# Two Swin blocks in strips: function tables called ahead on one element, and another order of the prologue

### What does this kernel compute?

```python
# x: (32, 56, 56, 96); two blocks, L0 with 4 heads, L1 with 12; windows of 7x7, shifted by 3
def block(x, L):
    h = windows(roll(layernorm(x) * g1 + b1, (-3, -3)))       # 49 tokens each
    q, k, v = split(h @ qkv_w + qkv_b)
    a = softmax(q * scale @ k.T + rel_bias + shift_mask)      # Exp
    x = x + roll(unwindow(a @ v @ proj_w + proj_b), (3, 3))
    m = gelu((layernorm(x) * g2 + b2) @ fc1_w + fc1_b)        # exact Gelu, 384 wide
    if L == 0:
        m = layernorm(m) * g3 + b3
    return x + m @ fc2_w + fc2_b
y = block(block(x, 0), 1)
```

### What does the change do?

ScalarE calls Gelu on a single element ahead of the first Gelu of an iteration, and Exp on a single element ahead of the first block's first Exp, in every iteration. In the prologue the first strip's transfer is issued ahead of the weights, the tables' transfers only after all weights have landed; memsets of `kM` and `vM` and the table's first half go to GpSimd; VectorE takes the first strip's statistics ahead of the second half of the table; TensorE waits for one step less.

```diff
         @block.scalar
-            for dst, src in tables:
-                act.dma_start(dst, src).then_inc(s_tables, 16)
+            act.wait_ge(s_const, NCONST)
+            act.dma_start(t_in, d["tab"]).then_inc(s_tables[0], 16)
+            for v, (dst, src) in enumerate(masks):
+                act.dma_start(dst, src).then_inc(s_tables[v], 16)
...
             act.wait_ge(s_w, NW)
+            act.wait_ge(s_table, 1)
+
+            def table_ahead(x, n):
+                if not x.known or x.i > 0:
+                    act.wait_ge(s_spark[n], x.count(1, 0))
+                act.activation(spark[n][:, :], ones[0:1, 0:1], {"Exp": ACT.Exp, "Gelu": ACT.Gelu}[n]).then_inc(s_spark[n], 1)
...
                 turned(s4, "A1")
+                table_ahead(Strip(i, 0), "Gelu")
                 gelu(s6, 1, 0)
...
                 seed(s4, 1, 2)
+                table_ahead(Strip(i, 0), "Exp")
                 exps(s2, 0, 0)
...
         @block.sync
-            for dst, src in loads:
-                sp.dma_start(dst, src).then_inc(s_const, 16)
...
+            load(Strip(0, 0), ahead=True)
+            for dst, src in loads:
+                sp.dma_start(dst, src).then_inc(s_const, 16)
...
         @block.tensor
-            pe.wait_ge(s_w, NW)
+            pe.wait_ge(s_w, NW - 1)
...
         @block.vector
-                dve.memset(kM[L][:, :, :], 0.0).then_inc(s_memset, 1)
-                dve.memset(vM[L][:, :, :, :, :], 0.0).then_inc(s_memset, 1)
...
-            dve.wait_ge(s_tables, NTABLES)
-            for v in (0, 1):
-                half = slice(v * NT, (v + 1) * NT)
-                done(dve.tensor_tensor(table[:, half], table[:, half], t_in, ALU.add))
...
+            stats(Strip(0, 0), "A0", ahead=True)
+            dve.wait_ge(s_tables[0], 32)
+            dve.wait_ge(s_tables[1], 16)
+            done(dve.tensor_tensor(table[:, NT:2 * NT], table[:, NT:2 * NT], t_in, ALU.add))
+            dve.wait_ge(s_table, 1)
             iterate(dve, body)
...
         @block.gpsimd
+            for L in (0, 1):
+                pool.memset(kM[L][:, :, :], 0.0).then_inc(s_memset, 1)
+                pool.memset(vM[L][:, :, :, :, :], 0.0).then_inc(s_memset, 1)
+            pool.wait_ge(s_tables[0], 32)
+            pool.tensor_tensor(table[:, 0:NT], table[:, 0:NT], t_in, ALU.add).then_inc(s_table, 1)
```

More of the change, by code:

```diff
@@ L140, in swin_program @@
         gate = sb("gate", [1, 1])
+        spark = {"Exp": sb("spark_exp", [1, 1]), "Gelu": sb("spark_gelu", [1, 1])}
         minus_half = sb("minus_half", [PT, PAIRS])
@@ L174, in swin_program @@
         s_const = sem("s_const")
-        s_tables = sem("s_tables")
+        s_tables = [sem(f"s_tables{v}") for v in (0, 1)]
+        s_table = sem("s_table")
         s_memset = sem("s_memset")
@@ L200, in swin_program @@
         s_s = pairsem("s_s")
+        s_spark = {n: sem("s_spark_" + n) for n in ("Exp", "Gelu")}
         s_ready = sem("s_ready")
@@ L267, in unit_buffer @@
             return u + L * UNITS[0]
-        tables = [(t_in, d["tab"])] + [(table[:, v * NT:(v + 1) * NT], d["mask"][:, v * NT:(v + 1) * NT]) for v in (0, 1)]
+        masks = [(table[:, v * NT:(v + 1) * NT], d["mask"][:, v * NT:(v + 1) * NT]) for v in (0, 1)]
         loads = [(ident[:, :], d["ident"])]
@@ L273, in swin_program @@
                       (rows[L][:, :], d[f"rows{L}"]), (wproj[L][:, :], d[f"wproj{L}"])]
-        NCONST, NTABLES = 16 * len(loads), 16 * len(tables)
+        NCONST = 16 * len(loads)
         NMEMSET, NW_BROW, NW = 13 + len(O_BANKS), 4, 27
@@ L299, in strip_of, with load @@
                 return tensor[bass.ds(x.i - x.off if x.off else x.i, 1), :, :].rearrange("a p c -> (a p) c")
-            def load(x):
-                if x.exists(ns):
+            def load(x, ahead=False):
+                if x.exists(ns) and (ahead or not x.known or x.i > x.off):
                     src = strip_of(x, d["x"])
@@ L810, in _ @@
             for L in (0, 1):
-                dve.tensor_copy(bfc2[L][:, :], ps[5 + L][0:PT, 0:C])
-            dve.wait_ge(s_tables, NTABLES)
-            for v in (0, 1):
-                half = slice(v * NT, (v + 1) * NT)
-                done(dve.tensor_tensor(table[:, half], table[:, half], t_in, ALU.add))
+                ins = dve.tensor_copy(bfc2[L][:, :], ps[5 + L][0:PT, 0:C])
+            done(ins, wait=False)
             dve.wait_ge(s_brow, 32)
@@ L822, in _, with stats @@
                 done(dve.tensor_copy(xqT_high[L][C:C + 1, :], xnT[L][C:C + 1, :]))
-            assert step[0] == NW
-            def stats(x, n):
-                if not x.exists(ns):
+            def stats(x, n, ahead=False):
+                if not x.exists(ns) or n == "A0" and x.known and x.i == x.off and not ahead:
                     return
@@ L964, in body @@
                 third_stats(s3)
+            stats(Strip(0, 0), "A0", ahead=True)
[3 more added lines that the diff above has]
+            dve.wait_ge(s_table, 1)
+            assert step[0] == NW
             iterate(dve, body)
```

### Where does the old version spend its time?

The page is one execution under the profiler, slowest core; times in us unless marked ns, Lnnn a source line. Parts: engine busy times, 40 slices in busy tenths (PEclk is TensorE's granted clock), DMA queues, the critical chain, the costliest instruction groups (busy, mean ns, idle before and its releaser), DMA issues.

```text
span 6766.4 us, 288144 instructions
## 1 busy us (share of the span) xinstructions
PE 6490.4 (96%) x97836; PEld 5930.6 (88%) x97836; DVE 5373.0 (79%) x19245; ACT 5582.5 (83%) x11780; POOL 4507.8 (67%) x4612
## 2 busy tenths in 40 slices
PE   6999999999999999999999999999999999999999
PEld 5988888888888888888888888888888888888888
DVE  5878787878888888888888888888888888888786
ACT  4888888888888888888888888888888888888887
POOL 3666666666666666666666666666666666666665
PEclk8999999999999999999999999999999999999998
DMA  2111111111111111111111111111111111111111
GB/s 62 52 48 48 49 48 49 48 49 47 49 47 49 47 49 48 49 48 49 48 49 48 49 48 49 48 50 47 50 47 50 47 49 47 49 48 48 48 48 36
DMA packets 604535, 327.88 MB, mean 48 GB/s; under 512 B 449917, under 2 KB 603903, under 8 KB 604095
## 3 DMA queue, kind: packets, MB, share of 16 engines
q1 hardware_dynamic: 603992, 322.32, 18.2%
q10 hardware_dynamic: 486, 4.82, 0.2%
HBM read 82.89 MB, written 38.54 MB: 18 GB/s over the span
## 4 chain that ended last, share of the span: by engine, by line
PE 95%; ACT 3%; issue 1%; DVE 1%; SPq 0%; DMA 0%; POOL 0%; ACTq 0%; DVEq 0%; POOLq 0%
PE ps L402 21%; PE ps L553 16%; PE ps L499 12%; PE ps L466 9%; PE ps L417 9%; PE ps L420 7%; PE ps L418 7%; PE ps L445 6%; PE ps L523 6%; ACT hid L705 2%; PE ps L560 2%; SPq L294 0%; ACTq L635 0%; DMA wproj<-in_wproj 0%; PE ps L396 0%
## 5 line engine op out<-in xcount | busy, mean ns | idle before, releaser
L975 POOL TENSOR_TENSOR rstdA<-var_epsA,minus_half 98x4 f32<-98x4 f32 x512 | 519.1, 1014 | 1646.4 <-DVE var_epsA L843 1646.3
L874 DVE TENSOR_TENSOR shifted<-ps,negmax 113x392 f32<-113x392 f32 x2048 | 1160.9, 567 | 213.0 <-DVE negmax L870 0.5
L870 DVE TENSOR_REDUCE negmax<-ps 113x8 f32<-113x392 f32 x2048 | 1143.5, 558 | 200.3 <-PE ps L466 200.3
L688 ACT ACTIVATE probsT<-ps 98x392 f32<-98x392 f32 x2048 | 959.2, 494 | 341.7 <-PE ps L402 341.1
L681 ACT ACTIVATE probs<-shifted 113x392 f32<-113x392 f32 x2048 | 1048.8, 524 | 124.1 <-DVE shifted L874 120.5
L402 PE MATMUL ps<-ident,probs 113*98 113x113 f32 x8192 | 1075.4, 264 | 9.1 <-ACT probs L681 6.2
L673 ACT ACTIVATE ps<-table 113x392 f32 (+1 forms) x2048 | 937.5, 493 | 8.7 <-DVE x_mid L897 2.6
L499 PEld LDWEIGHTS ps<-vM,probsT 98*49 98x49 f32 x32768 | 816.3, 125 | 137.3 <-issue 73.7
L499 PE MATMUL ps<-vM,probsT 98*49 98x18 f32 (+1 forms) x32768 | 899.5, 202 | 0.1
L402 PEld LDWEIGHTS ps<-ident,probs 113*98 113x98 f32 x8192 | 824.3, 129 | 48.0 <-ACT probs L681 12.1
L705 ACT ACTIVATE hid<-ps,bfc 128x392 f32<-128x392 f32 x1536 | 793.9, 600 | 12.0 <-PE ps L420 8.8
(11 more groups left out here) (104 smaller groups left out, 15405.9 us busy)
## 6 DMA issues: line engine op xcount, KB each, us to landing
kM<-kT SPq DMA_DIRECT2D x512, 85.8 KB
vM<-vA SPq DMA_DIRECT2D x1024, 41.3 KB
vM<-vA SPq DMA_DIRECT2D x1024, 38.3 KB
x_in<-in_x SPq DMA_DIRECT2D x256, 147.0 KB
x_again<-in_x SPq DMA_DIRECT2D x256, 147.0 KB
kM<-kT SPq DMA_DIRECT2D x1024, 36.8 KB
x_keep<-x_next SPq DMA_DIRECT2D x256, 147.0 KB
out_y<-y_out SPq DMA_DIRECT2D x256, 147.0 KB
```

The costliest lines, as they stand in the source:

```text
L688: act.activation(probsT[:, unit_buffer(L, u), :, :, :], free(ps[bank_of[f"T{L}{u}"]][0:PT, 0:1], (SP, 4), (64, 2), (1, TOK)), ACT.Copy).th ...
L870: dve.tensor_reduce(negmax[:, buf, :], s, AX.X, ALU.max, negate=True).then_inc(s_mx[L], 1)
L874: dve.tensor_tensor(shifted[0:SP, buf, :].rearrange("p (h k) -> p h k", k=TOK), s, free(negmax[:, buf, 0:1], (1, 8), (0, TOK)), ALU.add).t ...
L975: pool.tensor_tensor(rstd[n][:, :], var_eps[n][:, :], minus_half[:, :], ALU.pow).then_inc(s_rstd[n], 1)
```

### What were the times without the change?

| | |
|---|---|
| time of the profiled execution, its span | 6768.22 us, 6766.4 us |
| TensorE (PE) busy | 6490.4 us, 96% |
| ScalarE (ACT) busy | 5582.5 us, 83% |
| VectorE (DVE) busy | 5373.0 us, 79% |
| GpSimd (POOL) busy | 4507.8 us, 67% |
| mean granted clock of TensorE | 0.993 |
| chain that ended last | PE 95%, ACT 3%, issue 1%, DVE 1% |
| ACT_TABLE_LOAD at L705 (Gelu) | 258, 1283 ns each |
| transfers in 5 to 10 us, 10 to 15 us | 360, 427 GB/s |

### What was expected?

The prediction took TensorE to bound the kernel, busy 6490.4 of 6766.4 us. 6767 - 201 (Gelu wait) - 11 (prologue) = 6555 us, with some 5 us for small new waits 6560 us, range 6535 to 6615.

### What happened to the run time?

Change in run time: -4.0%.

The kernel takes 6498.72 us (median of 4 runs, 6495.65 to 6500.40) against 6767.28 us before: ratio 0.9602, 95% interval 0.9586 to 0.9619.

A forecast was written before the change was run, and what follows sets the result against it.

The forecast's parts named there:

- TensorE's whole wait of 0.82 us goes, 201 us: At the second block's first MLP product, the Gelu starts some 1.2 us earlier, ending TensorE's wait in 246 strips: 201 us gained.
- Loading Exp ahead gains nothing and costs one small call on an engine with room: On ScalarE, the Exp load already follows the last seed at once; loading it ahead gains nothing and costs one small call.
- all small new waits: Allowance of some 5 us added to the summed 6555 us, giving 6560 us.
- The prologue nets 11 us: In the prologue, weights first brings the first strip 10 to 20 us earlier; less about 4 us of loads, 11 us gained.
- these loads: Two to four table loads in the filling iterations that had none, costing about 4 us against the prologue's gain.
- The move of half the table to GpSimd: In the prologue, half of the 6.87 us of table additions leaves VectorE; GpSimd's half ends near 30 us.
- The real Gelu and Exp load again: Rival: tables load again behind the small calls; TensorE's wait stays, Exp adds up to 328 us, about 7090 us; slower 0.03.

### Why was the prediction wrong in size and right in kind?

The main cause of the 268.6 us is the one that was forecast: Gelu's table load no longer waits for TensorE. Put alone into the kernel before, the Gelu call on one element gives 281 us (6486.64 against 6767.80 us). The new prologue alone gives 10 us. The Exp call takes about 23 us of it back.

**"TensorE's whole wait of 0.82 us goes, 201 us" – mechanism right, this term mis-sized.** This was TensorE's wait before the second block's `k`, whose bank the Gelu empties. The Gelu came 1.27 us earlier, as forecast, and the wait went, but it was worth 1.037 us a strip, 255 us in 246 strips. The 0.82 us is the time between the recorded end of one product and the start of the next. TensorE normally starts the next product before the last one's recorded end, 0.22 us earlier at this place, and the wait took that overlap too. The row that shows all of it stood in the kernel before, among the waits of the weight loads:

```profile
PEld ps L417 <- ACT hid L705: 251.0, 246, 1.0
```

With two small unused copies between the call and the Gelu, which delayed the Gelu by 0.72 us, 114 us were lost before this product; the weight loads' row said 110.0 us, the products' idle row 61.8. The Trainium skill says why such rows mislead: by "TensorE: Matmul & The Clock Gate", section "Step-by-step: what each phase is for", the end of one product overlaps the start of the next, and by "Perfetto Trace Analysis", section "Tensor Engine Instruction (MATMUL, LD_WEIGHTS)", a product's end in the profile is estimated. The overlap of 0.22 us in this trace agrees with the first in kind and not in size, since the page's 128 cycles are 0.05 us at this stretch's granted clock of 1.00 (2.4 GHz), an estimate; the second no run here can show.

**The forecast followed the late Gelu to one product only.** ScalarE's copies behind the Gelu were late too. VectorE waited for one of them and held a second bank. In the kernel before, on VectorE:

```profile
3015.52 0.56 DVE L853 TENSOR_TENSOR xqT_low<-ps,xqT_high 96x392 fp32r<-96x392 f32 x1 [1.02 <-ACT xnT L632]
```

That ended at 3016.08, and the third slice of the second block's first MLP product, which uses the bank that it reads, started at 3016.22. The distance from the start of the product before fell from 0.469 to 0.385 us, a mean over 200 strips: 0.084 us each, 21 us more. That this bank is what holds the product shows in every trace: over 200 strips the slice starts 0.146 us after that VectorE instruction ends, with a scatter of 0.001 us, before and after the change and in all other runs. With the Gelu delayed by one or two copies the distance grew again by 0.06 us, and most of this gain was gone.

**"Loading Exp ahead gains nothing and costs one small call on an engine with room" – no gain, but a cost.** Without that call the kernel takes 6475.27 us instead of 6498.72. With a Copy in place of the Exp on one element it takes 6477.46, so the instruction is not what costs. In the changed kernel the copies that seed the first block's scores start 0.08 us later, and TensorE, whose scores begin 0.145 us after the seeds in every run, follows them: 0.082 us in 246 strips, 20 us, where the forecast allowed 5 us for all small new waits. What delays the seeds was not found; in the runs with the Exp call and one or two more copies behind the Gelu call they were on time.

**"The prologue nets 11 us" – about right.** Alone it gave 10 us, with an interval of 4 to 16. In the changed kernel the first strip is turned 12.6 us earlier (51.99 to 39.35), and 2 us of that are lost ahead of the first scores (10.7 us earlier, 60.19 to 49.53): from one to the other it takes 10.18 us with the two calls, 8.24 with the new prologue alone and 8.20 before. The forecast had 4 us for these loads. The move of half the table to GpSimd didn't relieve VectorE as assumed: a cast that takes 0.35 us took 6.82 while GpSimd added for 6.83.

**"The real Gelu and Exp load again" – did not happen.** All 524 loads stand at the calls.

The terms as measured, 255 + 21 - 20 + 10, give 266 us; 268.6 were measured.

### What carries over to other kernels?

In the kernel before the table load waited 1.52 us with the Gelu that it served. An engine that stands idle like this ahead of a change of function has room for a call on one element in front of that wait; where the load already followed the work at once, as for Exp, such a call gave nothing. When TensorE is the bound, price a wait from start to start of its products, and follow the late engine to everything else that it releases. The weight loads' row came close for the Gelu (251.0 for 255 us), but not everywhere: at the first block's scores it grew by 44 us where start to start says 20 and the kernel without the Exp call 23. Once TensorE has no slack, 0.08 us a strip elsewhere is already 20 us.

### What did the runs show of the hardware?

The load of a table started 0.02 us after the instruction before it ended (3011.10 to 3011.12), took 1.28 us, and the next instruction began 0.02 us later. "ScalarE: Activation LUTs" of the Trainium skill, section "What ACT_TABLE_LOAD costs", adds a drain of about 1.38 us to each change; no such time stands between the instructions here, and the measurement decides.

A cast on VectorE from SBUF to SBUF stood for as long as a GpSimd addition ran, 6.82 against 6.83 us, where the one before it took 0.35. "SBUF — State Buffer" of the Trainium skill, section "Terms", says that the two engines share a pair of ports, held for a whole instruction while the other is blocked; the trace agrees with it. It was not tried apart.
